# Other tiles of the last batch for GpSimd, and the last tile scaled, added and stored in two column halves

### What is the reference?

```python
x = x + xattn(layernorm(x), ctx_1024, Wq, bq, Wk, bk)
h = layernorm(x)
fuse = silu((h @ f8(gate_w)) * gate_scale) * ((h @ f8(up_w)) * up_scale)
x = x + (fuse @ f8(down_w)) * down_scale
```

### What does the change do?

In the last batch GpSimd adds the row tiles to tiles 1 and 2 (l = 0 and 1), and VectorE to tiles 3 and 4. Tile 4 is scaled, added and stored in two halves of 256 columns, so there are five stores of `y` in place of four, the last two of 128 KB. SyncE keeps the order of the tiles. The semaphores of odd tiles become semaphores of late tiles.

```diff
@@ SyncE
-            for l in range(LT):
-                if l % 2 == 0:
-                    sp.wait_ge(out_done, (NB - 1) * LT + (l // 2 + 1))
-                else:
-                    sp.wait_ge(odd_out_done, l // 2 + 1)
+            for l in range(2):
+                sp.wait_ge(out_done, (NB - 1) * LT + l + 1)
                 sp.dma_start(out_rows[NB - 1, :, l, :], y[:, l, :]).then_inc(out_landed, 16)
-            sp.wait_ge(out_landed, 16 * NB * LT)
+            sp.wait_ge(late_out_done, 1)
+            sp.dma_start(out_rows[NB - 1, :, 2, :], y[:, 2, :]).then_inc(out_landed, 16)
+            for i in range(2):
+                half = slice(i * (H // 2), (i + 1) * (H // 2))
+                sp.wait_ge(late_out_done, 2 + i)
+                sp.dma_start(out_rows[NB - 1, :, 3, half], y[:, 3, half]).then_inc(out_landed, 16)
+            sp.wait_ge(out_landed, 16 * (NB * LT + 1))
@@ GpSimd
             for i in range(LT // 2):
                 pool.wait_ge(y_done, (NB - 1) * LT + (i + 1))
-                nc.gpsimd.tensor_tensor(y[:, 2 * i, :], y[:, 2 * i, :], x_all[:, (NB - 1) * LT + 2 * i, :], ALU.add
+                nc.gpsimd.tensor_tensor(y[:, i, :], y[:, i, :], x_all[:, (NB - 1) * LT + i, :], ALU.add
                                         ).then_inc(out_done, 1)
@@ VectorE
-            def scale_last(l):
+            def scale_last(l, cols=slice(0, H)):
                 dve.wait_ge(acc_done, last * LT + (l + 1))
-                nc.vector.tensor_tensor(y[:, l, :], acc_bank[l][:], down_s[:], ALU.mult
-                                        ).then_inc([y_done, odd_y_done][l % 2], 1)
-
-            def add_residual(l):
-                dve.wait_ge(odd_y_done, l // 2 + 1)
-                nc.vector.tensor_tensor(y[:, l, :], y[:, l, :], x_all[:, last * LT + l, :], ALU.add
-                                        ).then_inc(odd_out_done, 1)
+                nc.vector.tensor_tensor(y[:, l, cols], acc_bank[l][:, cols], down_s[:, cols], ALU.mult
+                                        ).then_inc([y_done, late_y_done][l // 2], 1)
+
+            def add_residual(l, done, cols=slice(0, H)):
+                dve.wait_ge(late_y_done, done)
+                nc.vector.tensor_tensor(y[:, l, cols], y[:, l, cols], x_all[:, last * LT + l, cols], ALU.add
+                                        ).then_inc(late_out_done, 1)
+
 
             scale_last(0)
             scale_last(1)
             scale_last(2)
-            add_residual(1)
-            scale_last(3)
-            add_residual(3)
+            add_residual(2, 1)
+            for i in range(2):
+                half = slice(i * (H // 2), (i + 1) * (H // 2))
+                scale_last(3, half)
+                add_residual(3, 2 + i, half)
```

More of the change, by code:

```diff
@@ L151, in build_xattn_ffn @@
         residual_done, flaw_filled, flaw_copied = sem("residual_done"), sem("flaw_filled"), sem("flaw_copied")
-        odd_y_done = sem("odd_y_done")
-        odd_out_done = sem("odd_out_done")
+        late_y_done = sem("late_y_done")
+        late_out_done = sem("late_out_done")
         out_landed = sem("out_landed")
```

### What does the profiler show before the change?

The page is one execution under the profiler, slowest core; times in us unless marked ns, Lnnn a source line. Parts: engine busy times, 40 slices in busy tenths (PEclk is TensorE's granted clock), DMA queues, the critical chain, the costliest instruction groups (busy, mean ns, idle before and its releaser), DMA issues.

```text
span 364.8 us, 4309 instructions
## 1 busy us (share of the span) xinstructions
PE 356.7 (98%) x1485; PEld 196.3 (54%) x1485; DVE 201.8 (55%) x319; ACT 161.7 (44%) x252; POOL 106.3 (29%) x85
## 2 busy tenths in 40 slices
PE   8999999999999999999999999999999999999994
PEld 4544545455345555565555556555555655555553
DVE  0799797899975567356463324637233373333235
ACT  3674573735535524334366536345632233422230
POOL 0032002020000001009535554853670059930003
PEclk9999999999999999999999999999999999999998
DMA  7996743314200000000000000000000003500003
GB/s 245 429 410 213 294 139 113 119 57 124 106 2 1 0 0 0 0 0 0 2 0 0 0 0 1 0 3 1 0 0 0 0 0 149 198 0 0 0 0 115
DMA packets 7788, 24.81 MB, mean 68 GB/s; under 512 B 992, under 2 KB 1248, under 8 KB 6752
## 3 DMA queue, kind: packets, MB, share of 16 engines
q1 hardware_dynamic: 7632, 24.40, 18.2%
q10 hardware_dynamic: 144, 0.26, 0.2%
HBM read 20.46 MB, written 4.19 MB: 68 GB/s over the span
## 4 chain that ended last, share of the span: by engine, by line
PE 88%; DVE 9%; issue 2%; POOL 0%; ACT 0%; DVEq 0%; POOLq 0%
PE bank L787 22%; PE bank L788 22%; PE bank L796 12%; PE bank L797 12%; PE bank L744 8%; PE bank L710 4%; PE bank L720 4%; DVE raw L361 2%; PE bank L725 1%; PE bank L732 1%; DVE x_all L394 1%; DVE magic L354 1%; PE bank L750 1%; DVE y L551 1%; DVE hT_lo L399 1%
## 5 line engine op out<-in xcount | busy, mean ns | idle before, releaser
L475 DVE SCALAR_TENSOR_TENSOR attn<-bank,scales,attn 128x512 f32<-128x512 f32 x48 | 36.0, 750 | 102.9 <-PE bank L788 97.3
L796 PE MATMUL bank<-down_q,f_hi 128*128 (+1 forms) x188 | 82.7, 440 | 0.3 <-DVE f_lo L480 0.3
L797 PE MATMUL bank<-down_q,f_lo 128*128 (+1 forms) x188 | 74.3, 395 | 0.0
L787 PE MATMUL bank<-hT_hi,gate_q 128*128 128x512 f16 x192 | 73.2, 381 | 0.8 <-DVE magic L544 0.8
L788 PE MATMUL bank<-hT_lo,gate_q 128*128 128x512 f16 x192 | 72.8, 379 | 0.0
L787 PE MATMUL bank<-hT_hi,up_q 128*128 128x512 f16 x192 | 72.8, 379 | 0.0
L788 PE MATMUL bank<-hT_lo,up_q 128*128 128x512 f16 x192 | 72.8, 379 | 0.0
L675 ACT ACTIVATE f_hi<-attn 128x512 fp32r<-128x512 f32 x47 | 29.7, 632 | 86.4 <-DVE attn L475 86.4
L672 ACT ACTIVATE attn<-bank,scales 128x512 f32<-128x512 f32 x48 | 32.8, 683 | 60.2 <-PE bank L788 60.2
L744 PE MATMUL bank<-attnT,xT 128*128 128x512 f32 x128 | 56.9, 594 | 0.6 <-DVE x_all L394 0.4
L480 DVE TENSOR_TENSOR f_lo<-attn,f_hi 128x512 fp32r<-128x512 f32 x47 | 37.6, 800 | 32.8 <-ACT f_hi L675 32.8
(11 more groups left out here) (70 smaller groups left out, 340.7 us busy)
## 6 DMA issues: line engine op xcount, KB each, us to landing
raw<-in_w_all SPq DMA_DIRECT2D x18, 512.0 KB, 6.0
x_all<-in_x_rows SPq DMA_DIRECT2D x4, 1024.0 KB, 11.1
xT<-in_x_cols SPq DMA_DIRECT2D x4, 1024.0 KB, 7.9
out_x<-x_all SPq DMA_DIRECT2D x12, 256.0 KB, 2.1
ctxT<-in_ctx_cols SPq DMA_DIRECT2D x7, 256.0 KB, 6.4
out_x<-y SPq DMA_DIRECT2D x4, 256.0 KB, 2.1
ctxT<-in_ctx_cols ACTq DMA_DIRECT2D x1, 256.0 KB, 3.5
wT<-in_wqk SPq DMA_DIRECT2D x2, 128.0 KB, 3.3
```

The source lines that it names most:

```text
L475: nc.vector.scalar_tensor_tensor(fused[:, q, :], gu_bank[q][1][:], col(scales, j * 2 + (IT + q)), silu[:, q, :], ALU.mult, ALU.mult).then_ ...
L787: mm(dst[:], lhsT, hT_hi[:, k, :], start=(k == 0), stop=False)
L796: mm(acc_bank[l][:], hi[:, l * P:(l + 1) * P], rhs, start=start, stop=False)
L797: t = mm(acc_bank[l][:], lo[:, l * P:(l + 1) * P], rhs, start=False, stop=stop)
```

### How fast was the old version?

| what | value |
|---|---|
| time, median of 3 runs (lowest to highest) | 367.9 us (367.75 to 367.9) |
| profiled execution, its own time | 366.6 us |
| its span | 364.8 us |
| mean granted TensorE clock | 0.997 |
| TensorE busy | 356.7 us, 98% |
| VectorE busy | 201.8 us, 55% |
| GpSimd busy | 106.3 us, 29% |
| a store of `y`, 256 KB, median from issue to landing | 2.1 us |
| share of the chain that ended last: TensorE | 88% |
| share of the chain that ended last: VectorE | 9% |

### What was expected?

The prediction took the kernel to be bound by its tail of scalings, adds and four in-order stores. 768 KB instead of 512 KB left to store meant 2.0 us instead of 1.36, 0.65 us later: 368.5 us, range 367.9 to 369.0.

### What happened to the run time?

The kernel needs nearly the same time, 0.22% more.

The changed kernel takes 368.24 us (median of 22 runs, 367.35 to 369.01), the kernel before 367.4 us in the same comparison (22 runs, 366.75 to 368.09). The ratio is 1.0022, 95% interval 1.0013 to 1.003: 0.8 us slower (0.0022 x 367.4).

The account below looks back on a forecast made before the run.

Parts of the forecast that it names:

- GpSimd's second add would end when it did before: Tail of the last batch: GpSimd's second add still begins near 359.95 us and ends near 361.6, beside VectorE's adds.
- One more tile would be left to drain at 390 GB/s: Store queue at the end: 768 KB instead of 512 KB remain at 362.5 us, 2.0 us instead of 1.36, 0.65 later.
- the slow drain of shorter rows: Half-tile stores of tile 4: their shorter rows drain more slowly; named only in the strongest way past 0.2% slower.
- its worst case: Tail: VectorE's adds delay GpSimd to about 361.9 us and half-tile stores drain more slowly, giving 368.9 us.
- The halves would save nothing: Tile 4 in two halves: they can save nothing while the store queue is full.
- VectorE would end where it had: VectorE's end stays near 362.3 us, with half operations of 0.34 to 0.45 us each, hidden behind the stores.
- within 0.2%: Outcome for the whole kernel's time: within 0.2% of the time before, chance 0.59.
- slower by over 0.2%: Outcome for the whole kernel's time: slower than before by over 0.2%, chance 0.34.

### Why was the prediction right?

The main cause is the store queue. The stores are issued in the order of the tiles, and the change puts GpSimd's second add, which ends only 3.85 us after VectorE's first scaling of the last batch, on tile 2 in place of tile 3. The store of tile 3, ready 1.1 us before it, waits behind that, the queue runs dry, and when it flows again it has 768 KB to move in place of 512 KB. With nothing altered but the order of these two stores in the changed kernel, the stretch from VectorE's first scaling of the last batch to the end went from 7.76 us to 7.09 (before the change: 6.95).

- GpSimd's second add would end when it did before. Right: it ended 3.85 us after the first scaling against 3.80; it again lost time to an add of VectorE's (1.76 us against the 1.29 of its other add; before the change 1.72 against 1.29).
- One more tile would be left to drain at 390 GB/s, 0.65 us. Right in mechanism, and a little small in size. The data ended 0.82 us later: 0.04 because the burst began later behind GpSimd, 0.70 for the third tile (three whole tiles took 2.20 us, the two of before 1.50), and 0.08 because the two half tiles drain at 336 to 348 GB/s where a whole tile 4 has 377 to 393. With tile 4 whole again in the changed kernel the burst took 2.20 us in place of 2.28, and the stretch was 7.67 us in place of 7.76. The prediction had named the slow drain of shorter rows only as a part of its worst case; it belonged in the sum.
- The halves would save nothing. Right: with tile 4 halved and nothing else altered in the kernel before, the stretch was 7.05 us in place of 6.95, and the time 1.0002 of before (0.9992 to 1.0012).
- VectorE would end where it had, 4.4 us after the first scaling, with half operations of 0.34 to 0.45 us. Wrong by 0.5 us: it ended at 4.93 us. Both half scalings (0.41 us) and the second half add (0.43 us) were sized well, but the first half add took 1.04 us. It began at 362.49 and ended 0.29 us after GpSimd's add, which ran until 363.24. The sum had no term for GpSimd's second add holding up VectorE, though the last add before the change showed it with 1.03 us. It cost nothing, since the store queue was busy anyway: with tile 4 whole again in the changed kernel VectorE ended 0.53 us sooner and the stretch was only 0.09 us shorter.
- What was left out is SyncE's pace: four issues in a row, the later ones 0.43 to 0.45 us each, put the last one at 5.22 us after the first scaling, later than VectorE's end. It was hidden as well: with tile 4 halved in the kernel before, the last store was issued at 4.91 us and the stretch was 7.05; with tile 4 whole in the changed kernel it was issued sooner, at 4.73, and the stretch was longer, 7.67.
- The forecast of 368.5 us stood on 367.9 for the kernel before, so it meant 0.6 us more. Measured were 0.8 us more, on 367.4: the ratio is 1.0022 (1.0013 to 1.003), at the edge between "within 0.2%" and "slower by over 0.2%", which had 0.59 and 0.34 of the chances. That the time itself came so close, 368.24 against 368.5, is in part luck: a base that was 0.5 us too high made up for a loss that was 0.2 us too small.

The Trainium skill, "SBUF — State Buffer", section "Who interferes with whom", says that a VectorE instruction with two SBUF inputs contends with a GpSimd instruction that reads SBUF. By the same section of the Trainium skill it is an exclusive lock, and the order of issue decides who blocks. The traces agree: VectorE's half add took 1.04 us when it began beside a running GpSimd add and 0.43 us without one, and GpSimd's add took 1.76 us when it began just behind one of VectorE's and 1.29 us without.

### What carries over to other kernels?

At the end of a kernel, ask of each store in a queue issued in order what it waits for and how many bytes stand behind it: a slow producer belongs on the tile that is stored late, or its store behind those that are ready. Here the second of these undid the loss and gained nothing that the timed runs show. The chain of waits did not show this: it ends with VectorE's last add both before and after, while the DMA rate by slices showed an idle stretch and then a burst of three tiles. For effects of a few tenths of a microsecond, measure the tail from an event that the change can't touch.

### What did the runs show of the hardware?

Ahead of the tail the five profiled executions differ almost only in their first microseconds. The first attention scores on TensorE, far ahead of the change, start at 9.78 us before and 11.31 us after:

```profile
4.32 5.63 PE L710 MATMUL bank<-ctxT,wT 128*128 128x512 f32 x12
9.78 3.60 PE L720 MATMUL bank<-kT,qT 128*128 128x512 f32 x8
```

```profile
4.61 6.87 PE L716 MATMUL bank<-ctxT,wT 128*128 128x512 f32 x12
11.31 3.60 PE L726 MATMUL bank<-kT,qT 128*128 128x512 f32 x8
```

From there to VectorE's first scaling of the last batch it is 348.08 us in both (357.86 - 9.78 and 359.39 - 11.31), and 348.07 to 348.09 us in the three other kernels. So the 1.53 us between the two profiles arose in and just ahead of the first projections, in instructions that the change leaves alone. The traces tell where: after the change the first three of the twelve projection matmuls took 1.06 to 1.19 us each and the last eight 0.59 us, while before all twelve took 0.59 to 0.73. The trace's record of the granted clock begins, at full speed (2.4 GHz), at 7.60 us after the change and at 4.45 us before; it has no entry ahead of that, so that the long matmuls ran at the lower level (1.2 GHz) is inferred from their doubled pace, 0.85 us from start to start against 0.43. In both, TensorE had worked on its transposes since 1.7 us. In the three other kernels the record begins at 5.62, 7.15 and 7.48 us, and the first scores start 0.57, 1.28 and 1.48 us later than before: each time about half of the delay of the clock. Why the clock rose at different times stays open.

Stores with rows of 1 KB drain more slowly than those with 2 KB: 336 to 348 GB/s in the changed kernel (307 to 356 in the other two kernels with half tiles, where the last half was issued only just in time) against 377 to 393 where tile 4 was whole; single slices of the other whole tiles went from 336 to 410. The packets under 2 KB number 336 with half tiles, 64 with whole ones. In the changed kernel a packet of 1 KB took 48.7 ns in the mean and one of 2 KB 87.0, which is 12% more per byte. The Trainium skill, "DMA: Bandwidth & Descriptors", section "Specifications", gives 512 B as the smallest transfer for line rate; here the measurement decides, and at 1 KB some 12% was lacking in the changed kernel (342 against 390 GB/s).
